# A two-layer graph attention and expert network on one core: how score rows are stored and loaded, where constants are made, and who makes three of sixteen steps

## What was changed

1. `s_rows` becomes a table of H rows of 4096 scores: it is stored by 16 small DMAs, one for each t, and a partition's part of `SB` is one contiguous piece of 4 KB in both attentions.
2. In `project`, SyncE issues the `AB` loads ahead of all of x.
3. The block of constants is gone. GpSimd makes them inside projection 0, the identities first; TensorE waits for those (4 of them) before it transposes W. The zero rows are stored by SyncE after the last strip of `adj`.
4. Each group of `MB` waits until the group before it has landed, in both attentions.
5. In attention 1 ScalarE makes both steps of turns 7, 9 and 11 of each head, and VectorE 13 odd steps instead of 16.
6. In attention 0 TensorE waits for `cut`, does the 32 matmuls of 130 columns, waits for `masked`, and does the 64 of 65 columns.
7. In projection 0 VectorE takes the product out with 1 subtracted. In gate 0 exp gets 1 as its bias, the second addition becomes max(out, -1), and GpSimd's subtraction is gone.
8. In `experts`, VectorE copies the weights of tile s+1 ahead of the bias of tile s.

```diff
-def constants(nc, ident, ident16, eye, falls, tri, ones, firsts, slots, turns, places, counters, own, spare, fresh, xn_rows, y_rows):
...
+def constants(nc, pool, made, ident, ident16, eye, eye32, falls, tri, ones, firsts, slots, turns, places, counters, own, spare, fresh, none):
+
+    nc.gpsimd.memset(ident[:], 0.0).then_inc(made, 1)
+    nc.gpsimd.memset(ident16[:], 0.0).then_inc(made, 1)
+    pool.wait_ge(made, 2)
+    for m in (ident, ident16):
+        nc.gpsimd.affine_select(out=m[:], in_=m[:], compare_op=ALU.not_equal, fill=1.0, base=0,
+                                pattern=[[-1, P]], channel_multiplier=1).then_inc(made, 1)
...
+    pool.wait_ge(made, TABLES)
@@ project, SyncE
+            sp.wait_ge(zeroed, 1)
+            for k, a in enumerate((a_src, a_dst)):
+                for h in range(H):
+                    c, r = divmod(h * D, P)
+                    sp.dma_start(AB[r:r + D, c, k * H + h:k * H + h + 1], a[h:h + 1, :].rearrange("a d -> d a")).then_inc(w_loaded, 16)
             for g in range(8):
                 sp.dma_start(HB[:, 4 * g:4 * g + 4, :].rearrange("p (t b) d -> p t b d", b=2), xv[:, 2 * g:2 * g + 2]).then_inc(x_loaded[g], 16)
-                if g == 1:
-                    sp.wait_ge(zeroed, 1)
-                    for k, a in enumerate((a_src, a_dst)):
-                        for h in range(H):
-                            c, r = divmod(h * D, P)
-                            sp.dma_start(AB[r:r + D, c, k * H + h:k * H + h + 1], a[h:h + 1, :].rearrange("a d -> d a")).then_inc(w_loaded, 16)
...
                 sp.dma_start(rows[:, s % A, :], adj_v[s]).then_inc(rows_loaded[s % A], 16)
+            if tables is not None:
+                sp.wait_ge(made, TABLES)
+                for table in spares:
+                    for a in range(2):
+                        at = slice(N + a * P, N + (a + 1) * P)
+                        sp.dma_start(table[at, :], none[:, 0:table.shape[1]]).then_inc(cleared, 16)
+                sp.wait_ge(cleared, 32 * len(spares))
             sp.wait_ge(s_out, 2)
-            sp.dma_start(s_rows, SR[:].rearrange("r m b -> r (m b)")).then_inc(s_stored, 16)
-            sp.wait_ge(s_stored, 16)
+            for t in range(T):
+                sp.dma_start(s_rows[:, t * 2 * P:(t + 1) * 2 * P], SR[t * H:(t + 1) * H].rearrange("r m b -> r (m b)")).then_inc(s_stored, 16)
+            sp.wait_ge(s_stored, 16 * T)
...
+            if tables is not None:
+                pe.wait_ge(made, IDENTS)
             pe.wait_ge(w_loaded, 16 * n_w)
...
-                    ch.link(nc.vector.tensor_copy(two, ph[:, i % 2, :, 0:DM]))
+                    ch.link(nc.vector.tensor_scalar(two, ph[:, i % 2, :, 0:DM], -1.0, None, ALU.add))
@@ attention
+    ON_ACT = (7, 9, 11)
+    K = U - len(ON_ACT)
...
-                    sp.dma_start(SB[:, h % NSB, :].rearrange("p (t m) -> p t m", m=2 * P),
-                                 sv[h:h + 1, bass.ds(ib * (IB // (2 * P)), IB // (2 * P)), :].broadcast_to([P, IB // (2 * P), 2 * P])).then_inc(s_loaded[h % NSB], 16)
+                    sp.dma_start(SB[:, h % NSB, :], s_rows[h:h + 1, bass.ds(ib * IB, IB)].broadcast_to([P, IB])).then_inc(s_loaded[h % NSB], 16)
...
                     wait_apart(sp, tally, summed, iu + (U * (H - 1) + 4 * (g + 1)))
+                    if g:
+                        wait_apart(sp, tally, mask_loaded[g - 1], ib * 16 + 16)
...
-                        nc.scalar.activation(SS[:, u % NS, :].bitcast(F8).rearrange("p (i b) -> p b i", b=2)[:, 0, :], SB[:, h % NSB, :],
-                                             ACT.Sigmoid, bias=BIGD[:, 2 * t, h:h + 1], scale=STEEP, saturate=False).then_inc(stepped_act, 1)
+                        for b in range(1 + (t in ON_ACT)):
+                            last = nc.scalar.activation(SS[:, u % NS, :].bitcast(F8).rearrange("p (i b) -> p b i", b=2)[:, b, :], SB[:, h % NSB, :],
+                                                        ACT.Sigmoid, bias=BIGD[:, 2 * t + b, h:h + 1], scale=STEEP, saturate=False)
+                        last.then_inc(stepped_act, 1)
...
                 def step(u):
                     h, t = divmod(u, U)
+                    if t in ON_ACT:
+                        return
@@ attention_split: SB and MB as in attention; TensorE
+                    tiles = [(tt, bj, k) for tt in range(2) for bj in range(2) for k in range(NI)]
+                    wait_apart(pe, tally, cut, iq + (q + 1))
+                    for tt, bj, k in tiles:
+                        j = 4 * tp + 2 * tt + bj
+                        a, bi = divmod(k, 2)
+                        nc.tensor.matmul(sums[:, h % 2, a, bi, 0:2, :], m1[:, q % NM, tt, a, bi, bj], UV[:, h, j, 0:2, :],
+                                         start=j == 0 and bi == 0, stop=j == NT - 1, skip_group_check=True)
                     wait_apart(pe, tally, masked, iq + (C_MASKED + q + 1))
...
+                    for tt, bj, k in tiles:
+                        j = 4 * tp + 2 * tt + bj
+                        a, bi = divmod(k, 2)
+                        for part in range(2):
+                            last = nc.tensor.matmul(sums[:, h % 2, a, bi, 2, :], m0[:, q % NM, tt, a, bi, bj], UV[:, h, j, 2 + part, :],
+                                                    start=False, stop=j == NT - 1 and part == 1, skip_group_check=True)
@@ residual_gate
-                    nc.gpsimd.tensor_scalar(four(Y, g), four(Y, g), -1.0, None, ALU.add).then_inc(lowered, 1)
...
-                    nc.scalar.activation(four(XR, g), four(OUT, g), ACT.Exp).then_inc(exps, 1)
+                    nc.scalar.activation(four(XR, g), four(OUT, g), ACT.Exp, bias=ones[:, 0:1]).then_inc(exps, 1)
...
-                    dve.wait_ge(lowered, g + 1)
                     dve.wait_ge(exps, g + 1)
                     ch.link(nc.vector.scalar_tensor_tensor(four(Y, g), four(XR, g), 1.0, four(Y, g), ALU.min, ALU.add))
-                    ch.link(nc.vector.scalar_tensor_tensor(four(Y, g), four(OUT, g), 0.0, four(Y, g), ALU.max, ALU.add))
+                    ch.link(nc.vector.scalar_tensor_tensor(four(Y, g), four(OUT, g), -1.0, four(Y, g), ALU.max, ALU.add))
@@ experts, VectorE
             for s in range(1, TILES):
-                bias_part(s)
                 if s + 1 < TILES:
                     place_part(s + 1)
+                bias_part(s)
                 out_part(s - 1)
```

More of the change, by code:

```diff
@@ L28 @@
 ROW = DM + E
+IDENTS, TABLES = 4, 21
 class Chain:
@@ L143, in project @@
+def project(nc, tag, H, D, xv, w_rows, w_cols, a_src, a_dst, bias, ident, s_rows, UV, NEGD, BIGD, AL, BE, HB, mask=None, diagonal=None, tables=None):
     D1 = D + 1
@@ L189, in project @@
             m_stored = [sem(f"m_stored{k}") for k in range(2)]
+        if tables is not None:
+            fill, spares = tables
+            none = sb("none", [P, ROW], F32)
+            eye32 = sb("eye32", [P, 4 * P], F32)
+            made, cleared = sem("made"), sem("cleared")
         if diagonal is not None:
@@ L240, in _ @@
             nc.gpsimd.memset(AB[:], 0.0).then_inc(zeroed, 1)
+            if tables is not None:
+                fill(pool, made, eye32, none)
             pool.wait_ge(maxes, 1)
@@ L577, in mask @@
                     h, t = divmod(u, U)
-                    dve.wait_ge(stepped_dve, iu + (u + 1))
+                    dve.wait_ge(stepped_dve, ik + (K * h + t + 1 - sum(x <= t for x in ON_ACT)))
                     dve.wait_ge(stepped_act, iu + (u + 1))
@@ L877, in residual_gate @@
         x_loaded = [sem(f"x_loaded{g}") for g in range(NG)]
-        w_loaded, lowered, exps, added, stats, std, scaled, normed, turned, xt_ready = (sem(n) for n in
-            ("w_loaded", "lowered", "exps", "added", "stats", "std", "scaled", "normed", "turned", "xt_ready"))
+        w_loaded, exps, added, stats, std, scaled, normed, turned, xt_ready = (sem(n) for n in
+            ("w_loaded", "exps", "added", "stats", "std", "scaled", "normed", "turned", "xt_ready"))
         stored, logits, chain, diff, ex, hot, weighed, ranked, spread, listed = (sem(n) for n in
@@ L909, in _ @@
             sp.wait_ge(stored, 48 * NG + 32)
-        @block.gpsimd
-        def _(pool):
-            if elu:
-                for g in range(NG):
-                    pool.wait_ge(x_loaded[g], 16)
-                    nc.gpsimd.tensor_scalar(four(Y, g), four(Y, g), -1.0, None, ALU.add).then_inc(lowered, 1)
         @block.tensor
@@ L1341, in program, with fill @@
         TEX = sb0("TEX", [1, TILES], I32)
-        constants(nc, ident, ident16, eye, falls, tri, ones, firsts, slots, turns, places, counters, own, spare, fresh, xn_rows, y_rows)
+        def fill(pool, made, eye32, none):
+            constants(nc, pool, made, ident, ident16, eye, eye32, falls, tri, ones, firsts, slots, turns, places, counters, own, spare, fresh, none)
+        tables = (fill, [xn_rows] + y_rows)
         for n, L in enumerate(layers):
```

95 lines of the change are left out of this document (30 added, 65 removed).

## What the kernel has to compute

```python
def gnn0(x, adj, W, a_src, a_dst):             # H = 4 heads of D = 64
    h = (x @ W.T).reshape(B, H, D)
    e_src, e_dst = einsum('bhd,hd->bh', h, a_src), einsum('bhd,hd->bh', h, a_dst)
    e = leaky_relu(e_src[:, None, :] + e_dst[None, :, :], 0.2)
    e = where(adj[:, :, None], e, -inf)
    alpha = softmax(e, axis=1)
    return elu(einsum('ijh,jhd->ihd', alpha, h).reshape(B, H * D))
def gnn1(x, adj, W, a_src, a_dst, bias): ...   # the same with H = 8 heads of 32, a bias and no elu
def ffn(x, Wg, bg, W1, b1, W2, b2): ...        # the best 2 of 8 experts by a softmax gate, exact gelu
x = x + gnn0(layernorm(x), adj, ...)
x = x + ffn0(layernorm(x), ...)                # hidden size 1024
x = x + gnn1(layernorm(x), adj, ...)
x = x + ffn1(layernorm(x) * gamma + beta, ...) # hidden size 512
```

## Where the time went without the edit

| what | value |
|---|---|
| median of three executions | 2780.59 us (2779.1 to 2787.43) |
| the profiled execution's own time | 2775.76 us |
| its span in the trace | 2773.5 us |
| TensorE busy | 2299.5 us, 83% |
| VectorE busy | 1935.7 us, 70% |
| ScalarE busy | 1449.1 us, 52% |
| GpSimd busy | 411.8 us, 15% |
| DMA | 201.37 MB, mean 73 GB/s |

### Profiler output for the unedited kernel

The page is one execution under the profiler, slowest core; times in us unless marked ns, Lnnn a source line. Parts: engine busy times, 40 slices in busy tenths (PEclk is TensorE's granted clock), DMA queues, the critical chain, the costliest instruction groups (busy, mean ns, idle before and its releaser), DMA issues. The chain is left out here.

```text
span 2773.5 us, 87958 instructions
## 1 busy us (share of the span) xinstructions
PE 2299.5 (83%) x35590; PEld 2192.7 (79%) x35590; DVE 1935.7 (70%) x3131; ACT 1449.1 (52%) x1699; POOL 411.8 (15%) x325
## 2 busy tenths in 40 slices
PE   5659999999449999999561997987997996678887
PEld 4559999999439999999541997987997995567776
DVE  4868898989654444444276998997998997644444
ACT  4668787877412222221144876876876885222232
POOL 1000000000312333333100000000000000056664
PEclk9869999999559999999785999998999997589999
DMA  5751211110428222222302112123112103263333
GB/s 203 253 189 22 78 35 62 49 48 11 160 82 248 36 40 37 39 40 34 93 20 91 26 26 79 26 25 79 26 26 79 26 11 109 77 191 60 62 61 45
DMA packets 150346, 201.37 MB, mean 73 GB/s; under 512 B 22801, under 2 KB 108209, under 8 KB 149681
## 3 DMA queue, kind: packets, MB, share of 16 engines
q1 hardware_dynamic: 105776, 140.42, 17.3%
q0 software_dynamic: 27648, 38.36, 8.6%
q10 hardware_dynamic: 16512, 16.78, 1.7%
HBM read 140.79 MB, written 54.73 MB: 70 GB/s over the span
## 5 line engine op out<-in xcount | busy, mean ns | idle before, releaser
L641 PE MATMUL L1a_po<-L_UV,L1a_M 128*128 128x132 f16 x8192 | 735.4, 223 | 128.4 <-DVE L1a_M L583 113.1
L641 PEld LDWEIGHTS L1a_po<-L_UV,L1a_M 128*128 128x128 fp8e4 x8192 | 729.0, 99 | 115.5 <-issue 114.1
L643 PEld LDWEIGHTS L1a_po<-L_UV,L1a_MB 128*128 128x128 fp8e4 x8192 | 726.0, 99 | 29.7 <-issue 29.7
L643 PE MATMUL L1a_po<-L_UV,L1a_MB 128*128 128x66 f16 x8192 | 735.7, 194 | 12.3 <-issue 12.3
L554 ACT ACTIVATE L1a_SS<-L1a_SB,L_BIGD 128x1024 fp8e4<-128x1024 f32 x512 | 572.2, 1153 | 143.1 <-DVE L1a_M L583 132.3
L807 PE MATMUL L0a_po<-L_UV,L0a_M 128*128 128x130 f16 x4096 | 508.2, 220 | 37.9 <-DVE L0a_M L742 31.8
L810 PEld LDWEIGHTS L0a_po<-L_UV,L0a_M 128*128 128x128 fp8e4 x8192 | 507.4, 98 | 3.5 <-issue 3.5
L810 PE MATMUL L0a_po<-L_UV,L0a_M 128*128 128x65 f16 x8192 | 508.3, 195 | 0.2 <-issue 0.2
L708 ACT ACTIVATE L0a_SS<-L0a_SB,L_BIGD 128x1024 fp8e4<-128x1024 f32 x384 | 412.9, 1143 | 95.4 <-DVE L0a_M L742 95.4
L807 PEld LDWEIGHTS L0a_po<-L_UV,L0a_M 128*128 128x128 fp8e4 x4096 | 405.7, 99 | 36.0 <-issue 36.0
L573 DVE TENSOR_SCALAR L1a_SS<-L1a_SB,L_NEGD 128x1024 uint8<-128x1024 f32 x512 | 381.7, 746 | 34.8 <-issue 18.4
(11 more groups left out here) (314 smaller groups left out, 2607.4 us busy)
## 6 DMA issues: line engine op xcount, KB each, us to landing
L0p_rows<-in_adj SPq DMA_DIRECT2D x32, 512.0 KB, 5.1
mask_t<-L0p_blk ACTq DMA_DIRECT2D x8, 2048.0 KB, 11.1
L0a_MB<-mask_t SPq DMA_DIRECT2D x16, 1024.0 KB, 6.1
L0e_W<-in_L_ffn_W SPq DMA_DIRECT2D x16, 1024.0 KB
L1a_SB<-L_s_rows SPq DMA_DIRECT2D x32, 512.0 KB, 8.5
L1a_MB<-mask_t SPq DMA_DIRECT2D x16, 1024.0 KB, 5.1
L0a_SB<-L_s_rows SPq DMA_DIRECT2D x16, 512.0 KB, 5.9
L1e_W<-in_L_ffn_W SPq DMA_DIRECT2D x16, 512.0 KB
```

The lines of the kernel that those rows point to most:

```text
L641: nc.tensor.matmul(o[:, 0:2 * W], m1[:, u % NM, q, bi, bj], uv, start=j == 0 and at == 0, stop=j == NT - 1, skip_group_check=True)
L643: last = nc.tensor.matmul(o[:, 2 * W:3 * W], mb[:, t, q, bi, bj], uv[:, W:2 * W], start=False, stop=j == NT - 1, skip_group_check=True)
```

## Measured

Run time went down by 3.6%.

The changed kernel takes 2682.71 us (median of four, 2678.78 to 2683.75) against 2781.0 of the kernel before; the ratio is 0.9642, with a 95% interval of 0.9622 to 0.9661, so 94 to 105 us faster. Its profiled execution took 2683.75 us, its span is 2681.8 us, 91.7 less than the span before.

| stage | before | after | difference | predicted |
|---|---|---|---|---|
| ahead of the first load | 16.4 | 0.8 | -15.7 | A: -14.7 |
| projection 0 | 149.1 | 153.7 | +4.6 | in A |
| attention 0 | 542.1 | 524.7 | -17.5 | B, C: -7 |
| gate 0 | 110.9 | 99.4 | -11.4 | D: -10 |
| experts 0 | 545.0 | 546.3 | +1.3 | E: -0.5 |

The account below looks back on a forecast made before the run. TensorE was taken to bound attention 0, and to lose 89 us in attention 1, partly to late code. Terms A to H sum to -84.8 us: 2691 against the profiled execution, with 4.8 about 2695; 8-in-10 range 2674 to 2736.

Parts of the forecast that it names:

- A: Start and projection 0: without the constants block ahead, loads and the first strip come sooner, -14.7 us (-12 to -15.6).
- B: Attention 0, start: the first scores land sooner and TensorE starts already at `cut`, -3.5 us (-1 to -5).
- C: Attention 0, steady: matmul order changes no work, `cut` saves small gaps at heads' starts, -3.5 us (0 to -6).
- D: Gate 0: VectorE no longer waits for GpSimd and its additions are not slowed, -10 us (-7 to -13).
- E: Experts: copying weights earlier gives little, as the copy was barely off the path, -0.5 us (-5 to +3).
- F: Projection 1: `AB` loads go ahead of x, so two groups of x land later, +1.4 us (0 to +4).
- G: Attention 1, start: mask groups loaded in turn let the first masking start sooner, -14 us (-5 to -15).
- H: Attention 1, rest: "issue" waits -24, pace around stops -7, block turns -9; in all -40 us (0 to -50).
- R4: Rival, attention 0: short matmuls in a run cost 51.3 ns instead of 36.5, giving 2816 us; chance 0.04.
- R5: Rival, end of projection 0: SyncE's tail becomes the bound, up to +7 us; inside the range, no chance given.
- R3: Rival, experts: the `WS` waits are real and go, -45 us, giving 2650 us; chance 0.04.
- R2: Rival, attention 1: ScalarE binds, +0.9 us for each of 32 heads, giving 2724 us; chance 0.07.

Follow-up runs that it names:

- e1: Changed kernel with score rows stored and loaded as before (pieces of 1 KB, one store): 2744.03 us, ratio 0.9881.
- e4: Kernel before with only the score rows changed (16 stores by head, 4 KB a partition loaded in one piece): 2730.07 us, ratio 0.9836.
- e6: Changed kernel with the score row order of before but rows of 1088 bytes instead of 1024: 2695.87 us, ratio 0.9676.
- e9: Changed kernel with the four groups of masks issued without waiting for each other, in both attentions: 2676.89 us, ratio 0.9641.
- e2: Changed kernel with no double step on ScalarE, VectorE making all 16 odd steps of a head: 2697.05 us, ratio 0.9720.
- e3: Changed kernel with score rows as before and VectorE making all odd steps: 2746.43 us, ratio 0.9912.
- e7: Changed kernel with TensorE's order of before in attention 0 (one wait for masked, then triples): 2692.48 us, ratio 0.9662.
- e11: Changed kernel with zero rows stored behind strip 20, score rows behind strip 27, and layer 1's attention vectors loaded behind two groups of x: 2677.57 us, ratio 0.9650.
- e12: Kernel before with only TensorE's order in attention 0 changed (32 long matmuls from cut on, then 64 short ones): 2769.48 us, ratio 0.9973.

## Looking back

### Why the prediction held, and where it missed

The time is nearer than the steps. By spans the sum was 84.8 us and 91.7 were gained; C alone gave 9.8 more than forecast, while A, E, F and G together fell 9.4 short, so part of the agreement is luck. Two of the prediction's readings were off: the attentions hold 1381 us, not 1370, and the smallest gains of all parts together would leave about 2763, not 2740. Neither moves the forecast.

**Attention 1 (G, H): -56 against -54.** TensorE's "issue" waits do come from the score loads: they go and come with the row layout alone (e1, e4, e6), and the packets of q8 show that it is the code that comes late behind them. G was -12.0 for -14, but by another way than I gave: I had the mask groups sharing the DMA engines with each other, and e1 and e9 show that loading them in turn gives next to nothing; it was the three score loads ahead of them, since with the rows alone (e4) the first masking came 11.0 us after their issue. In H I said the turns between blocks would give 9; they gave 5.9. The waits gave all of 27.3, not 24, and 10.7 came as a better pace. That pace I had put down to the stops, and this was wrong: with the stops gone in e4, TensorE started 12.4 us sooner after the scores' issue, the waits gave 27.3 and the turns between blocks 6.6, which is 46.3, but the stage gained only 42.2. The pace became better only when VectorE was relieved of three steps (13.6 us, e2). "The three steps alone give nothing" held within the noise (e3 against e1).

**Attention 0 (B, C): -17.5 against -7.** This is the step that failed. B was right: TensorE starts 10.2 us after the first score issue instead of 14.4, -4.2 for -3.5. C was -13.3 for -3.5. I had split the triple of 124.3 ns into a long matmul of 51.3 and two short ones of 36.5, with the short one's price taken as the difference to a pair of the other attention, and concluded that order costs nothing. In runs of their own kind a long one takes 57 ns and a short one 31.6: together 120. In e7's triples the starts lie 56, 34 and 33 ns apart, so it is the short ones that cost more beside a long one. The mix of the two kinds had its own cost, and averages over two mixes can't tell the prices of the parts. R4, the rival that went the other way, rested on the same unknown and is refuted by its own number: it needed 46.9 ns for a short one in a run, and got 31.6.

By the Trainium skill (TensorE: Matmul & The Clock Gate, Back-to-back issue gap) a lone gap is columns / 2.4 + 2.5 ns at the higher clock: 56.7 and 29.6 ns for 130 and 65 columns, close to 57 and 31.6. The 81 ns that it gives for sustained pairs of load and matmul of 128 columns are not what this case shows, although each of these matmuls has a load of 128 columns of its own.

**Start and projection 0 (A): -11.1 against -14.7.** The first strip came at 21.7, as worked out (21.4). Between the first strip and ScalarE's last mask store passed 121.9 us instead of 119.9, and the end behind it grew by 1.4. That end is R5 in part: SyncE's 16 stores took 14.06 us, 0.88 each, not the 0.41 that I took from a row with free DMA engines; e11 gives back 1.0 of it. What lengthened the strips by 2 us is open; kernels with the same projection 0 have it at 151.6 to 155.2 us in their profiled executions.

**Gate 0 (D): -11.4 against -10**, by the wait as worked out (12.07 to 3.72), and no addition of line 1008 takes longer than 1226 ns now, where one took 2043. **Projection 1 (F): +3.0 against +1.4**, with e11 between 0.4 and 2.5 below. **Experts (E): +1.7 in both together against -0.5**, which is no change that can be told, since experts 0 alone takes 545.0 to 548.0 us in the three kernels that have it as before (before, e4, e12). TensorE's weight loads still wait 63.1 us in layer 1 with the copy moved ahead, which refutes R3:

```profile
L1206 PEld LDWEIGHTS L1e_p<-L1e_XT,L1e_WS 128*128 128x128 f32 x1152 | 136.1, 194 | 63.1 <-issue 63.0
```

The name of the releaser changed from the copy to "issue", the idle time (62.1 before) didn't. **R1** did not come, and neither did **R2**: ScalarE is 95% busy in the middle of attention 1 without binding it.
